# A transformer layer with routed experts on one core: five weight pieces' low halves on GpSimd, and a new order of the part ahead of the loop

### What is the reference?

```python
h = take(weight, x)
h = h + attention(layernorm(h), qkv_proj, qkv_bias, out_proj, out_bias)
h = h + experts(layernorm(h), Wg, bias_corr, W1, W2, Ws1, Ws2)
# attention: 16 heads of 16, over the 8 rows of x that share a column
# experts: 16 of them, 256 -> 128 -> 256 with relu squared, scores = sigmoid(h @ Wg.T),
# the best 2 of 4 groups, of these the best 4 experts, weights scaled to sum 2.5;
# beside them one shared expert of width 256 for all tokens
```

### What was edited?

Pieces 9 to 13 get their low halves from GpSimd. The counter w_lo becomes two, one for each engine; wait_pieces splits a count into them. Beside that the written order ahead of the loop is new on four engines; period(b) is the same. The core of the diff (line numbers left out):

```diff
-        w_lo = sem("w_lo")
+        w_lo = [sem("w_lo_vector"), sem("w_lo_pool")]
+        PIECES_ON_POOL = (9, 10, 11, 12, 13)
+        def wait_pieces(eng, count):
+            on_pool = sum(1 for k in PIECES_ON_POOL if k < count)
+            if count > on_pool:
+                eng.wait_ge(w_lo[0], count - on_pool)
+            if on_pool > 0:
+                eng.wait_ge(w_lo[1], on_pool)
+        def piece_low(eng, ns, k):
+            _src, hi, lo = PIECES[k]
+            eng.wait_ge(w_hi, k + 1)
+            ns.tensor_tensor(lo, staged(k), hi.bitcast(f32), ALU.subtract).then_inc(w_lo[int(k in PIECES_ON_POOL)], 1)
...
 # GpSimd
             gather_first(0)
-            gather_first(1)
             rstd_of(0, 0)
             constants_small()
+            gather_first(1)
+            bias_in(0)
             constants_spread()
-            bias_in(0)
+            weight_lo(9)
+            weight_lo(10)
+            weight_lo(11)
             sum_of(0, 0)
...
             sum_of(0, 6)
+            weight_lo(12)
             rstd_of(1, 0)
...
             root_of_sum(0)
+            weight_lo(13)
             sum_of(1, 0)
...
 # ScalarE
+            weight_hi(4)
             normalise(0, 0)
-            weight_hi(4)
...
             qkv_out(0, 4)
+            spread_in()
+            qkv_out(0, 5)
             weight_hi(9)
-            qkv_out(0, 5)
-            spread_in()
             weight_hi(10)
             exponent(0)
             probs_high(0)
+            weight_hi(11)
             normalise(0, 1)
...
 # VectorE
             product(0, 7)
-            weight_lo(9)
+            norm_stats(0, 1)
             scores_max(0)
             scores_sum(0)
-            norm_stats(0, 1)
...
 # TensorE
             score(0, 0)
+            score(0, 1)
             qkv(0, 5)
-            score(0, 1)
+            warm(4)
...
             logits(0)
-            up(0, 0)
             logits_back(0)
             score(1, 2)
+            warm(4)
             score(1, 3)
+            warm(4)
+            qkv(1, 5)
+            warm(4)
+            up(0, 0)
+            warm(4)
             up(0, 1)
             up(0, 2)
-            warm(4)
-            warm(4)
             spread_probs(1, 0)
             weights_transpose(0)
             spread_probs(1, 1)
-            warm(4)
```

More of the change, by code:

```diff
@@ L280, in product_on @@
             if blk == 0 and t == 0:
-                eng.wait_ge(w_lo, RING_FREE)
+                wait_pieces(eng, RING_FREE)
             if t < 4:
@@ L377, in block_io @@
                 sp.sem_inc(h1_free, 1)
-            sp.wait_ge(w_lo, CWB_FREE)
+            wait_pieces(sp, CWB_FREE)
             weights_io(0)
@@ L531, in square @@
                 if n == 0:
-                    act.wait_ge(w_lo, P_FREE)
+                    wait_pieces(act, P_FREE)
                 wait(act, hid_lo, n - 1)
@@ L712, in _ @@
             exponent(1)
+            qkv_out(1, 5)
+            probs_high(1)
             square(0, 0)
-            probs_high(1)
-            qkv_out(1, 5)
+            weight_hi(13)
+            weights_out(0)
             square(0, 1)
-            weights_out(0)
             for b in range(B + 1):
@@ L726, in weight_lo @@
             def weight_lo(k):
[L727 to L729 removed]
+                piece_low(dve, nc.vector, k)
             def weigh(blk, e):
@@ L1058, in _ @@
             weight_lo(2)
+            norm_stats(0, 0)
             weight_lo(3)
-            norm_stats(0, 0)
             weight_lo(4)
@@ L1150, in up @@
                 if b == 0:
-                    pe.wait_ge(w_lo, up_pieces(e))
+                    wait_pieces(pe, up_pieces(e))
                 up_taken(pe, n - 2)
@@ L1163, in down @@
                 if blk == 0:
-                    pe.wait_ge(w_lo, down_pieces(e))
+                    wait_pieces(pe, down_pieces(e))
                 if e == 0:
@@ L1194, in qkv @@
                     if blk == 0:
-                        pe.wait_ge(w_lo, PIECES_QKV)
+                        wait_pieces(pe, PIECES_QKV)
                     pe.wait_ge(xT_lo[0], nth(blk, 1, 1))
@@ L1241, in out_projection @@
                 if blk == 0:
-                    pe.wait_ge(w_lo, PIECES_ATT)
+                    wait_pieces(pe, PIECES_ATT)
                 pe.wait_ge(o_lo, nth(blk, 2, 2))
```

35 lines of the change are left out of this document (13 added, 22 removed).

### What did one profiled run look like?

One profiled execution on the slowest core, in us unless ns is written; L12 is line 12 of the kernel. 1 busy time (PEld: TensorE's weight loads), 2 busy tenths in 40 slices (PEclk: granted clock), 3 DMA queues, 4 the chain that ended last, 5 costly groups with the idle time before them and its releaser, 6 DMA issues.

```text
span 1245.7 us, 19787 instructions
## 1 busy us (share of the span) xinstructions
PE 1198.8 (96%) x7428; PEld 1013.5 (81%) x7428; DVE 1021.5 (82%) x1732; ACT 597.0 (48%) x1056; POOL 503.8 (40%) x717
## 2 busy tenths in 40 slices
PE   3689999999999999999999999999999999999998
PEld 3357888797888878788887888879788887878897
DVE  4989798897979889787888978788897878888643
ACT  4334645454464545446454544544455454444443
POOL 7355435163542516354251635425263451516000
PEclk9898999999999999999999999999999999999999
DMA  6002222032222213222121322213132221312232
GB/s 225 1 18 69 70 68 89 31 105 67 86 69 69 75 45 104 68 87 68 57 82 51 103 68 86 69 30 108 52 102 69 72 82 34 104 35 91 64 108 63
DMA packets 34127, 91.64 MB, mean 74 GB/s; under 512 B 4720, under 2 KB 13296, under 8 KB 34032
## 3 DMA queue, kind: packets, MB, share of 16 engines
q1 hardware_dynamic: 30960, 81.99, 20.2%
q0 software_dynamic: 3072, 8.39, 2.2%
HBM read 81.46 MB, written 8.91 MB: 73 GB/s over the span
## 4 chain that ended last, share of the span: by engine, by line
PE 93%; DVE 4%; POOL 1%; issue 1%; ACT 1%; DMA 0%; DVEq 0%; POOLq 0%; ACTq 0%; SPq 0%
PE psY L1170 33%; PE psH L1155 32%; PE psB L1201 10%; PE psB L1217 4%; PE psA L1248 4%; PE psB L1236 2%; PE psA L1236 2%; PE psA L1260 1%; DVE ring L288 1%; PE psB L1187 1%; PE psA L1187 1%; PE psY L1281 1%; POOL xin L401 1%; PE psA L1274 1%; PE psA L1267 0%
## 5 line engine op out<-in xcount | busy, mean ns | idle before, releaser
L1170 PE MATMUL psY<-w_hi,hid_hi 128*128 128x256 f32 x1152 | 326.1, 283 | 0.0
L1170 PE MATMUL psY<-w_hi,hid_lo 128*128 128x256 f32 x1152 | 323.8, 281 | 0.0
L1170 PE MATMUL psY<-w_lo,hid_hi 128*128 128x256 f32 x1152 | 323.3, 281 | 0.0
L534 ACT ACTIVATE p_sb<-r_sb 128x512 f32<-128x512 f32 x288 | 181.2, 629 | 255.1 <-DVE r_sb L739 212.5
L536 ACT ACTIVATE hid_hi<-r_sb 128x512 fp32r<-128x512 f32 x288 | 180.0, 625 | 215.4 <-PE psY L1170 212.8
L739 DVE SCALAR_TENSOR_TENSOR r_sb<-psH,cwB 128x512 f32<-128x512 f32 x256 | 173.7, 684 | 83.3 <-PE psH L1155 79.1
L1170 PEld LDWEIGHTS psY<-w_hi,hid_hi 128*128 128x128 f32 x1152 | 217.0, 188 | 20.9 <-DVE hid_lo L745 11.7
L1155 PE MATMUL psH<-xT_hi,w_hi 128*128 128x512 f32 x576 | 230.8, 401 | 1.2 <-ACT r_sb L529 1.2
L1155 PE MATMUL psH<-xT_hi,w_lo 128*128 128x512 f32 x576 | 228.5, 397 | 0.0
L1155 PE MATMUL psH<-xT_lo,w_hi 128*128 128x512 f32 x576 | 227.8, 395 | 0.0
L1170 PEld LDWEIGHTS psY<-w_lo,hid_hi 128*128 128x128 f32 x1152 | 216.9, 188 | 9.3
(11 more groups left out here) (138 smaller groups left out, 1854.3 us busy)
## 6 DMA issues: line engine op xcount, KB each, us to landing
cwB<-cw_dram SPq DMA_DIRECT2D x128, 512.0 KB, 3.7
out<-h SPq DMA_DIRECT2D x32, 256.0 KB, 3.2
xin<-table,idx POOLq DMA_INDIRECT x64
ring<-w_t SPq DMA_DIRECT2D x4, 256.0 KB, 6.3
h<-w_t SPq DMA_DIRECT2D x2, 512.0 KB, 7.6
ring<-w_t SPq DMA_DIRECT2D x1, 512.0 KB, 6.6
p_sb<-w_t SPq DMA_DIRECT2D x2, 256.0 KB, 7.0
cwB<-w_t SPq DMA_DIRECT2D x1, 512.0 KB, 7.8
```

The lines of the kernel that those rows point to most:

```text
L534: nc.scalar.activation(p_sb[:, n % 2, :], r_sb[:, n % 2, :], ACT.Square)
L1170: last = nc.tensor.matmul(psY[:, j // 2, (j % 2) * D:(j % 2 + 1) * D], hid[a][:, e % R, j * P:(j + 1) * P], W2[b][:, e, :], start=(e == 0 ...
```

### How fast was the old version?

| | us |
|---|---|
| median of 3 runs | 1248.94 (1248.72 to 1251.21) |
| the profiled execution | 1247.4 |
| its span | 1245.7 |
| TensorE busy | 1198.8 (96%) |
| VectorE busy | 1021.5 (82%) |
| ScalarE busy | 597.0 (48%) |
| GpSimd busy | 503.8 (40%) |

### What did the forecast say?

TensorE's own work bounds everything behind up(0, 3), so only that start counts. Terms -1.7 + 1.8 + 0.1 - 1.1 = -0.9, with 0.1 for colder spread matmuls -0.8: from 1248.94 to 1248.1 us, range 1245.5 to 1250.4.

### Did it help?

Run time stayed within half a per cent, down by 0.29%.

The changed kernel took 1245.92 us (median of 7 runs, 1244.92 to 1246.68), the kernel before beside it 1249.28 us (7 runs, 1248.72 to 1251.21): ratio 0.9971, 95% interval 0.996 to 0.9983. That is 3.4 us or 0.3% less; 0.8 us were forecast. The profiled executions took 1245.5 and 1247.4 us. Executions of the kernel before differ among themselves by 2.5 to 4.9 us within one set, and its profiled one is faster than all seven of this set, so the two traces show only 1.9 of the 3.4 us.

The account below looks back on a forecast made before the run.

Parts of the forecast that it names:

- Step 1: Kernel start: block 1's gathers go behind the first rstd on GpSimd, so qkv(0, 0) starts 1.7 us earlier.
- The fear for weight_hi(4): Start: piece 4's transfer, now ahead of the normalise, might land late, starting it at 18.0 us, 0.9 later than before.
- Step 2: Block 0's products: GpSimd's affine selects take turns with VectorE at the shared port, giving back 1.8 us.
- Step 3: Block 0's attention, up to qkv(1, 0): pieces 9, 10 and 11 move to GpSimd at nearly no cost, +0.1 us.
- Step 4: Block 1, up to up(0, 3): moving pieces 12 and 13 off VectorE brings 1.1 us, about half their slots.
- (a): TensorE at 68 us: the clock falls earlier and recovers by 67.4, another 1.5 us gone: 1246.6 us; chance 0.2.
- (b): Block 0's products keep the port and VectorE gains both slots of pieces 12 and 13 in full: 1245.2 us; chance 0.13.
- (c): Block 1's gathers take 1.9 us each, pushing bias_in and affine selects among the products: 1250.1 us; chance 0.12.
- (d): Start: piece 4's transfer lands late, +2.65 us there, partly hidden by the port sequence: about 1249.8 us; chance 0.03.
- (e): GpSimd's pieces cost VectorE through the port what they cost before, block 1's gain all gone: 1249.2 us; chance 0.1.

Follow-up runs that it names:

- e_both: Changed kernel with GpSimd's affine selects and bias_in ahead of block 1's gathers, and qkv(0, 5) ahead of score(0, 1) without the fill behind it: 1247.58 us.
- b_pieces: Kernel before with all five low-half weight pieces (9 to 13) on GpSimd, ScalarE's high halves moved as needed, otherwise the old order: 1254.38 us.
- a_pieces_dve: Changed kernel's new order, but with all five low-half weight pieces back on VectorE at their old places: 1249.68 us.
- b_fill: Kernel before with only the fill matmuls between spread_probs(0, 1) and transpose_rows(0, 1) placed as in the changed kernel: 1249.64 us.
- e_spread_first: Changed kernel with GpSimd's start reordered to small constants, affine selects, bias_in, then block 1's gathers; TensorE's order unchanged: 1244.89 us.
- b_warm: Kernel before with eight more groups of fill matmuls where TensorE idles, two of them ahead of qkv(1, 0): 1247.92 us.
- best: Changed kernel with eight more fill groups and GpSimd's start in the order small constants, affine selects, bias_in, gathers: 1243.6 us.

### Why was the prediction right and wrong?

The forecast was 1248.1 us with a range of 1245.5 to 1250.4; 1245.92 is near its lower end. Of the classes "within 0.2%" had 0.69 and "faster" 0.23, and the measured 0.3% is faster (its interval begins at 0.17%). The sum was right in sign and too small; several steps missed. That the time lies within the range is in part luck: step 1 and step 3 missed by 2.5 us to the slow side, and a turn and a clock that no step counted on made up for it with 3.2 us. One of the prediction's own signs of being wrong came true, the granted clock between 66 and 72 us (1.00 in place of 0.50).

**Step 1** (-1.7, measured -0.6). The idea holds: rstd starts once the statistics are done. But in this trace the third gather of block 0 started 0.05 us behind a low half of VectorE (6.39 against 6.34) and took 1.73 us in place of 0.95, xin arrived 0.6 us later (statistics from 11.14, not 10.55), and the rstd operation took 1.47 us, so that nmr ended at 16.33 and not at 15.3. The new start alone gained 1.5. The fear for weight_hi(4) was unfounded: the normalise started right behind nmr, at 16.36.

**Step 2** (+1.8, measured +1.46). Right in kind: the affine selects take 6.08 us, the products 11.51 in place of 9.17. The end of product(0, 7) was put at 39.2 and came at 39.92, because step 1 had given less.

**Step 3** (+0.1, measured +1.40 at s_max and -1.88 behind it). The failing step. It put s_max near 40.5 without costing TensorE's new order there, in which qkv(0, 5) and a fill group stand ahead of the last scores; slower products made TensorE idle 2.5 us, the clock fell, and the scores queued behind them. More fill gave this back (40.67). The pieces on GpSimd took 2.35 to 2.50 us as said, and started at 41.03 and not at 39.2, since the cast of piece 9 waits behind the late qkv_out(0, 5); e_both and b_pieces show that this wait is a gain, as early pieces cost the products 2.2 us (e_both) and 4.5 us (b_pieces). The -1.88 goes with the turn between the position sums. The prediction held VectorE's work in that stretch for unchanged, as its instructions are the same; it did not look at who comes first where both engines sum.

**Step 4** (-1.1, measured -0.98 from the products of block 1 to up(0, 3)). Right: cho gained 1.25 beyond the shift at the products (forecast 1.1), probs_low(1) 1.0 (forecast 0.75), and the routing addition waited for GpSimd's bias_in, 1.69 us. The two slots of pieces 12 and 13 are worth 1.3 us in either order (a_pieces_dve and b_pieces above).

**Rivals.** (a), no slow clock at 68 us, with a chance of 0.2, is what happened: 1.3 us of the estimated 1.5, and TensorE idled 1.2 us ahead of qkv(1, 0) in place of 2.0. Its reason, fill groups that let the clock fall earlier, was not borne out: in the changed kernel the clock stays at 1.00 from 60 to 72 us, and b_fill has the same groups and did not gain. What the fourteen traces show in its place is the shorter idle time, which comes with the shorter stretch; e_spread_first, with the changed kernel's order of TensorE, has the long stretch, 2.05 us of idle time and the low clock. By these traces the turn is worth 1.9 us and brings the 1.3 of the clock with it; as said, that is a regularity and not an intervention. (b) and (c) did not come in as a whole; of the four gathers of block 1 one took 1.85 us, the others 0.95 to 1.24. (d) and (e) did not come in.

**The sum.** Forecast -1.7 + 1.8 + 0.1 - 1.1 = -0.9; measured -0.61 + 1.46 + (1.40 - 1.88) - 1.28 - 0.98 = -1.9. Step 1 gave 1.1 less, s_max cost 1.4, the turn gave 1.9, the clock 1.3. What is between 1.9 in the traces and 3.4 in the medians belongs to the spread of the kernel before. The traces show one place that can make it, the low clock behind 104 us (b_fill above, 2.3 us), which none of the seven traces with the new order of TensorE has; how many executions of the kernel before have it is not known.

### What carries over to other kernels?

- Work that is moved to the other engine of a shared port is free or costs far more than it saves, depending on what lies beside it; look for the other engine's instructions with two SBUF inputs in each window it may fall into, and for whose small instructions would have to take turns (ten of 3.3 us in all became 7.7). Price the move and the order as one change: here each half by itself gained nothing.
- Where two engines run chains of short operations by turns, read from the trace who arrives first and by how much. If that is under half a microsecond, any edit ahead can flip it, and a sum of durations does not tell which way it falls.
- Look at TensorE's idle time ahead of each matmul group on the chain: a few matmuls that stand in front of awaited ones cost nearly double when the clock has fallen (0.43 us from one to the next in place of 0.23). Fill there kept the clock up and took 2.5 us off the changed kernel, but fill that was still running when qkv(1, 0) was due made the stretch longer (b_warm 19.5 us, best 18.7).
- One trace is one execution. Where the low clock falls decides 2 us here, so compare traces mark by mark to the end of the part that changed, and not only at the place that an experiment is about.
